# Expert owners read four at a time, and the last stage of a Mamba-plus-MoE kernel run six units ahead

## The diff under test

The owners are loaded four tiles at a time. In the last stage TensorE makes six ups before the first down, and stays six ahead; the product of silu and up is kept in the room of the unit's own transposed rows (which its up has read by then), so it needs no ring of four; mean, variance, spread and shift get a place per unit, so waits for a ring place fall away. ScalarE takes the roots of a pair ahead of the normalising of the pair before, VectorE the inverses of a pair after the second mix of the next pair (before: after the first mix of it), and GpSimd's plane additions run four units ahead of the shifts in place of three. The sizes of all operations stay as they are.

```diff
@@ -1424,7 +1424,7 @@
 FULL_TILES = (2 * (ROWS - T) - NE * (P - 1)) // P // BODY * BODY
 LOADS = 4
 LATE_TILES = SLOT_TILES - FULL_TILES
-OWNERS = 20
+OWNERS = 4
 OWNERS_AT = [*range(0, FULL_TILES, OWNERS), *range(FULL_TILES, SLOT_TILES, OWNERS)]
 BEST_TILE, AHEAD_TILE = 1, 6
 COLUMNS_TILE, SCATTER_TILE = 4, 9
@@ -1479,7 +1479,7 @@
         pad_rows = x1_t[:, PADS_ROOM:LAST].rearrange("p u k t -> p (u k t)")[:, 0:NE * ROW].rearrange("p (e f) -> p e f", e=NE)
         mixed_rows = x1_t[:].rearrange("p u k (h f) -> p u (k h) f", f=DM)
         before_rows = x1_t[:, BEFORE_ROOM:PADS_ROOM].rearrange("p u k t -> p (u k t)")[:, 0:TT * ROW].rearrange("p (t f) -> p t f", t=TT)
-        hidden = sb("hidden", [P, 4, T])
+        hidden = x1_t[:, :, 0]
 
         following = kept.following
         pad = sb("pad", [1, NE], U32)
@@ -1500,10 +1500,10 @@
         row = sb("row", [1, SLOT_TILES], U32)
         home = sb("home", [P, RING], U32)
         weight = sb("weight", [P, RING])
-        moe_mean_var = sb("moe_mean_var", [P, 4, TT, 2])
-        moe_stats = sb("moe_stats", [P, 4, TT, 6])
-        moe_spread = sb("moe_spread", [P, 4, TT])
-        moe_shift = sb("moe_shift", [P, 4, TT])
+        moe_mean_var = sb("moe_mean_var", [P, UNITS, TT, 2])
+        moe_stats = sb("moe_stats", [P, UNITS, TT, 6])
+        moe_spread = sb("moe_spread", [P, UNITS, TT])
+        moe_shift = sb("moe_shift", [P, UNITS, TT])
 
 
         NG = 6
@@ -1597,7 +1597,7 @@
         COLUMNS_BEFORE = 6
 
         FULL_AT, KEPT_AT, PADS_AT, LATE_AT = 12, 15, 16, 30
-        HALVES = UNITS - 4
+        LEAD, ENDING = 6, UNITS - 2
 
         block = ctx.enter_context(nc.Block())
 
@@ -1751,18 +1751,16 @@
                 nc.gpsimd.tensor_tensor(gathered[:, i % NG, 0], gathered[:, i % NG, 0], gathered[:, i % NG, 1], ALU.add).then_inc(planes_added, 1)
 
             def shift(i):
-                q = i % 4
                 pool.wait_ge(inverse, i + 1)
-                wait(pool, out_ready, (i - 3) * TT)
-                nc.gpsimd.tensor_tensor(moe_shift[:, q], moe_mean_var[:, q, :, 0], minus_one[:], ALU.mult).then_inc(shifted, 1)
+                nc.gpsimd.tensor_tensor(moe_shift[:, i], moe_mean_var[:, i, :, 0], minus_one[:], ALU.mult).then_inc(shifted, 1)
                 pool.wait_ge(shifted, 2 * i + 1)
-                nc.gpsimd.tensor_tensor(moe_shift[:, q], moe_shift[:, q], moe_spread[:, q], ALU.mult).then_inc(shifted, 1)
-
-            for i in range(3):
+                nc.gpsimd.tensor_tensor(moe_shift[:, i], moe_shift[:, i], moe_spread[:, i], ALU.mult).then_inc(shifted, 1)
+
+            for i in range(4):
                 add_planes(i)
             for i in range(UNITS):
-                if i + 3 < UNITS:
-                    add_planes(i + 3)
+                if i + 4 < UNITS:
+                    add_planes(i + 4)
                 shift(i)
 
         @block.scalar
@@ -1815,40 +1813,37 @@
 
             def gate(i):
                 act.wait_ge(up_ready, i + 1)
-                wait(act, down_ready, i - 3)
-                nc.scalar.activation(hidden[:, i % 4], g_ps[:, i % 2], ACT.Silu).then_inc(silu_ready, 1)
+                nc.scalar.activation(hidden[:, i], g_ps[:, i % 2], ACT.Silu).then_inc(silu_ready, 1)
 
             def root(i):
                 act.wait_ge(norm, (i + 1) * MOE_NORM)
-                wait(act, out_ready, (i - 3) * TT)
-                nc.scalar.activation(moe_spread[:, i % 4], moe_mean_var[:, i % 4, :, 1], ACT.Sqrt, bias=eps[:, 0:1]).then_inc(std, 1)
+                nc.scalar.activation(moe_spread[:, i], moe_mean_var[:, i, :, 1], ACT.Sqrt, bias=eps[:, 0:1]).then_inc(std, 1)
 
             def normalise(i):
-                q, rows = i % 4, mixed_rows[:, i]
+                rows = mixed_rows[:, i]
                 act.wait_ge(shifted, 2 * (i + 1))
                 for tt in range(TT):
-                    nc.scalar.activation(rows[:, tt], rows[:, tt], ACT.Identity, scale=moe_spread[:, q, tt:tt + 1],
-                                         bias=moe_shift[:, q, tt:tt + 1]).then_inc(out_ready, 1)
+                    nc.scalar.activation(rows[:, tt], rows[:, tt], ACT.Identity, scale=moe_spread[:, i, tt:tt + 1],
+                                         bias=moe_shift[:, i, tt:tt + 1]).then_inc(out_ready, 1)
                 act.wait_ge(out_ready, (i + 1) * TT)
                 act.dma_start(d["out"][i], rows).then_inc(out_stored, 16)
 
             act.wait_ge(made, MADE)
-            for i in range(4):
+            for i in range(LEAD):
                 gate(i)
-            for i in range(0, HALVES, 2):
-                gate(i + 4)
-                gate(i + 5)
+            for i in range(0, ENDING, 2):
+                if i + LEAD < UNITS:
+                    gate(i + LEAD)
+                    gate(i + LEAD + 1)
+                root(i)
+                root(i + 1)
                 if i > 0:
                     normalise(i - 2)
                     normalise(i - 1)
+            for i in range(ENDING, UNITS):
+                normalise(i - 2)
                 root(i)
-                root(i + 1)
-            normalise(HALVES - 2)
-            normalise(HALVES - 1)
-            root(HALVES)
-            for i in range(HALVES, UNITS):
-                if i + 1 < UNITS:
-                    root(i + 1)
+            for i in range(UNITS - 2, UNITS):
                 normalise(i)
 
         @block.tensor
@@ -1989,16 +1984,16 @@
                 wait(pe, mixed, i - 1)
                 for tt in range(TT):
                     at = slice(tt * P, (tt + 1) * P)
-                    one = nc.tensor.matmul(d_ps[i % 2][:, tt], hidden[:, i % 4, at], w_down[:, SHARED], start=True, stop=True)
+                    one = nc.tensor.matmul(d_ps[i % 2][:, tt], hidden[:, i, at], w_down[:, SHARED], start=True, stop=True)
                 one.then_inc(down_ready, 1)
 
-            for i in range(4):
+            for i in range(LEAD):
                 up(i)
             pe.wait_ge(y_ready, SLOT_TILES)
             for i in range(UNITS):
                 down(i)
-                if i + 4 < UNITS:
-                    up(i + 4)
+                if i + LEAD < UNITS:
+                    up(i + LEAD)
 
         @block.vector
         def _(dve):
@@ -2188,36 +2183,38 @@
             def gate_shared(i):
                 dve.wait_ge(silu_ready, i + 1)
                 dve.wait_ge(up_ready, i + 1)
-                V.tensor_tensor(hidden[:, i % 4], hidden[:, i % 4], u_ps[:, i % 2], ALU.mult).then_inc(hidden_ready, 1)
+                V.tensor_tensor(hidden[:, i], hidden[:, i], u_ps[:, i % 2], ALU.mult).then_inc(hidden_ready, 1)
 
             def mix(i):
-                q, rows = i % 4, mixed_rows[:, i]
+                rows = mixed_rows[:, i]
                 at = i * MOE_NORM
                 dve.wait_ge(down_ready, i + 1)
                 dve.wait_ge(planes_added, i + 1)
                 V.tensor_tensor(rows, d_ps[i % 2], gathered[:, i % NG, 0], ALU.add).then_inc(mixed, 1)
                 dve.wait_ge(mixed, i + 1)
                 for tt in range(TT):
-                    V.bn_stats(moe_stats[:, q, tt], rows[:, tt]).then_inc(norm, 1)
+                    V.bn_stats(moe_stats[:, i, tt], rows[:, tt]).then_inc(norm, 1)
                 for tt in range(TT):
                     dve.wait_ge(norm, at + tt + 1)
-                    V.bn_aggr(moe_mean_var[:, q, tt], moe_stats[:, q, tt]).then_inc(norm, 1)
+                    V.bn_aggr(moe_mean_var[:, i, tt], moe_stats[:, i, tt]).then_inc(norm, 1)
 
             def invert(i):
                 dve.wait_ge(std, i + 1)
-                V.reciprocal(moe_spread[:, i % 4], moe_spread[:, i % 4]).then_inc(inverse, 1)
-
-            for i in range(4):
+                V.reciprocal(moe_spread[:, i], moe_spread[:, i]).then_inc(inverse, 1)
+
+            for i in range(LEAD):
                 gate_shared(i)
             for i in range(UNITS):
                 mix(i)
-                if i + 4 < UNITS:
-                    gate_shared(i + 4)
-                if 2 <= i <= HALVES and i % 2 == 0:
+                if i + LEAD < UNITS:
+                    gate_shared(i + LEAD)
+                if i % 2 == 1 and 3 <= i < ENDING:
+                    invert(i - 3)
+                    invert(i - 2)
+                if i == ENDING:
                     invert(i - 2)
                     invert(i - 1)
-                if i > HALVES:
-                    invert(i - 1)
+            invert(ENDING)
             invert(LAST)
 
 
```

## The computation

```python
x = _layernorm(x + mamba(x))                      # most of the span; not touched by the change
router_logits = sigmoid(x @ gate_w + gate_b)
expert_values, expert_indices = top_k(router_logits, k=2)
expert_values = expert_values / sum(expert_values)
selected = mlp(x, experts[expert_indices])        # silu(x @ wg) * (x @ wu) @ wd, inner width 128
y = x + mlp(x, shared_wg, shared_wu, shared_wd) + sum(expert_values * selected)
out = _layernorm(y)
```

## Baseline

| what | before |
|---|---|
| median of three runs | 2795.64 us |
| the profiled execution | 2798.29 us, span 2796.2 us |
| mean granted TensorE clock | 0.962 |
| TensorE busy, 2600 to 2680 us, and 2700 to 2760 us | 77.70 of 80 us, 60.0 of 60 us |
| last stage, one unit on TensorE | up 3.43 us, down 1.73 us |
| last stage, one unit on VectorE | gate 0.65 to 0.69, mix 1.2, statistics 1.41, aggregation 0.36 us |
| last stage, one unit on ScalarE | silu 0.60, normalising 2.07 us, 2.6 to 2.8 us from one start to the next of a pair |
| last stage, one plane addition on GpSimd | 2.35 us |
| starts of the normalisings from 2758 us on | 2758.21, 2760.85, 2768.53, 2771.22, 2776.14, 2778.88, 2782.52, 2785.43, 2788.32, 2791.09 |

### Profiler output for the unedited kernel

How to read it: one execution, slowest core, us unless ns; L and a number is a source line. 1 busy time by engine, 2 the same in 40 slices (tenths; PEclk the granted TensorE clock), 3 DMA queues, 4 the chain that set the end, 5 groups by cost and what they waited for, 6 DMA issues and landing times. The chain is left out here.

```text
span 2796.2 us, 37204 instructions
## 1 busy us (share of the span) xinstructions
PE 2552.1 (91%) x9666; PEld 1453.1 (52%) x9666; DVE 2294.0 (82%) x3736; ACT 1831.7 (66%) x3659; POOL 2289.3 (82%) x2129
## 2 busy tenths in 40 slices
PE   6889999999999998989898999999999988799997
PEld 2445454545445454545454545454545445488864
DVE  3889898989899898989898989898989979754555
ACT  5576766767685867676767676676767574355537
POOL 1889898979898988989898979898989898565654
PEclk8999999999999999999999999999999989899998
DMA  3233343433333333343433333333333333477666
GB/s 86 94 103 118 100 125 100 128 97 121 108 115 115 106 106 115 112 113 115 109 117 110 115 98 125 100 128 96 121 107 115 117 106 119 172 221 228 197 198 224
DMA packets 249004, 349.64 MB, mean 125 GB/s; under 512 B 75863, under 2 KB 123611, under 8 KB 248412
## 3 DMA queue, kind: packets, MB, share of 16 engines
q1 hardware_dynamic: 230892, 294.08, 35.6%
q0 software_dynamic: 15600, 44.79, 4.5%
q10 hardware_dynamic: 2304, 8.39, 0.8%
HBM read 288.72 MB, written 58.45 MB: 124 GB/s over the span
## 5 line engine op out<-in xcount | busy, mean ns | idle before, releaser
L685 POOL TENSOR_TENSOR hc<-h,c_rep 128x512 f32<-128x512 f32 x832 | 1054.2, 1273 | 160.6 <-PE y_ps L1040 78.8
L1040 PE MATMUL y_ps<-hc,dg_inv 128*128 128x512 f32 x1664 | 869.9, 616 | 26.5 <-POOL hc L685 23.4
L668 POOL TENSOR_TENSOR h<-x_conv,b_rep 128x512 f32<-128x512 f32 x640 | 808.6, 1272 | 87.9 <-DVE h L1233 43.8
L1233 DVE TENSOR_TENSOR_SCAN h<-a_ps,carry,h 128x512 f32<-128x512 f32 x640 | 807.3, 1272 | 12.4 <-ACT score L836 10.5
L778 ACT ACTIVATE a_ps<-dt,a_mat 128x512 f32<-128x512 f32 x640 | 436.7, 685 | 482.2 <-DVE h L1233 468.2
L1062 PEld LDWEIGHTS g_ps<-b_steps,x_conv_rows 128*128 128x128 f32 x3072 | 408.9, 198 | 276.6 <-issue 276.6
L1217 DVE SCALAR_TENSOR_TENSOR h<-a_ps,h 128x512 f32<-128x512 f32 x640 | 429.9, 672 | 72.1 <-ACT a_ps L778 65.5
L1062 PE MATMUL g_ps<-b_steps,x_conv_rows 128*128 128x128 f32 x3072 | 428.7, 284 | 44.3 <-DVE h L1241 17.5
L1040 PEld LDWEIGHTS y_ps<-hc,dg_inv 128*128 128x128 f32 x1664 | 291.8, 194 | 311.7 <-issue 202.7
L778 ACT ACTIVATE h<-dt,a_mat 128x512 f32<-128x512 f32 x384 | 269.9, 712 | 2.3 <-POOL hc L685 1.5
L1115 PE MATMUL work<-room 128*128 128x512 f32 x512 | 250.0, 593 | 1.9 <-ACT room L906 1.1
(11 more groups left out here) (268 smaller groups left out, 3582.2 us busy)
## 6 DMA issues: line engine op xcount, KB each, us to landing
c_rep<-bc_rows SPq DMA_DIRECT2D x512, 256.0 KB, 3.4
b_rep<-bc_rows SPq DMA_DIRECT2D x320, 256.0 KB, 3.7
gathered<-slot_rows SPq DMA_DIRECT2D x144, 129.5 KB, 2.4
gathered<-y_planes SPq DMA_DIRECT2D x32, 512.0 KB, 6.6
x_t<-in_x_t SPq DMA_DIRECT2D x16, 512.0 KB, 5.0
x_tok<-in_x_tok SPq DMA_DIRECT2D x16, 512.0 KB, 4.8
out<-x_t ACTq DMA_DIRECT2D x16, 512.0 KB, 3.3
x_t_rows<-y_gated SPq DMA_DIRECT2D x15, 512.0 KB, 5.7
```

The lines of the kernel that those rows point to most:

```text
L668: nc.gpsimd.tensor_tensor(h[:, i % SLOTS, e], x_conv[:, u[1] % 2, chunk(i, e)], b_rep[:, n % BS], ALU.mult).then_inc(u_ready, 1)
L685: nc.gpsimd.tensor_tensor(hc[:, i % HCS, e], h[:, i % SLOTS, e], c_rep[:, i % CS], ALU.mult).then_inc(hc_pool, 1)
L1040: nc.tensor.matmul(y_ps[:, e], by, hc[:, i % HCS, e], start=first_one, stop=(i % HALF == HALF - 1)).then_inc(summed, 1)
L1233: nc.vector.tensor_tensor_scan(slot, a_ps[:, e], slot, before_it, ALU.mult, ALU.add).then_inc(scanned, 1)
```

## Expected

TensorE was taken to set the expert stage's pace, and the order on ScalarE to be what counts in the changed last stage. Some 10 us gained against 8.5 lost gave 2794 us, between 2786 and 2801.

## Measured

Run time stayed within half a per cent, down by 0.17%.

The changed kernel takes 2792.48 us (median of 22 runs, 2787.41 to 2797.67), the kernel before, run beside it, 2798.18 us (22 runs). The ratio is 0.9983, with a 95% interval from 0.9976 to 0.999: 0.17% faster, about 4.8 us by the ratio (the two medians lie 5.7 us apart), clear of noise and inside the 0.3% either way that the prediction held for likeliest.

What follows compares the result with a forecast made beforehand.

Steps and rivals of the forecast that it cites:

- Short loads hide, long ones don't: Expert stage: loads of four owners hide behind queued matmuls; 8 us gone, about 1 at first load, 1 to 2 of half clock.
- A ring through VectorE sets the last stage's pace: Last stage: silu, gate, mix, second gate, inverses, shift bring the next normalising at 12.3 us, 2 us more per pair.
- The sum of the last stage: Last stage: three slower pairs, then six mixes and eight normalisings; last normalising near 2800, before 2791.09; some 8.5 us lost.
- the delay of the first mix: Last stage: TensorE's work stays the same, so six ups ahead only delay the first mix, by 6.9 us.
- The way to the other side: Last stage: ring doesn't bind, tail shortens by 3 us, kernel takes 2783 us; faster by over 0.3% had chance 0.21.

## Looking back

### Why the prediction was right

The main cause of the outcome is that a gain of some 12 us, in the expert stage and just ahead of it, was half undone by a loss of 5.5 us in the last stage. With the owners loaded by fours and nothing else the kernel took 0.9962 of the time before (interval 0.9948 to 0.9976); with the new last stage and nothing else 1.0022 (1.0012 to 1.0032); with both 0.9983 (0.9976 to 0.999), 2792.48 us against 2798.18.

**Short loads hide, long ones don't: right, and a little too small.** The prediction put the stalls behind loads of twenty registers at 8 us, the first load at 1 and the low clock after them at 1 to 2, some 10 in all. The traces show 11.8 us. Of them 1.7 us lie ahead of the first tile, where the first load fell from 1.57 to 0.53 us; the other 10.1 are the expert stage's. There the stalls behind the loads fell from 8.4 to 0.3 us (8.1 gained), TensorE's busy time from 240.8 to 238.1 us for the same matmuls (2.7 gained), and a new wait for VectorE gave 0.7 back. In the kernel with nothing but the short loads the two parts are 1.9 and 10.7 us, 12.6 together. The clock's part can be read at the longest stall of the kernel before. TensorE stood idle for 2.00 us up to 2547.60; over 2543 to 2553 us the granted clock was 0.83, a mean of its two levels (2.4 and 1.2 GHz), and the four matmuls of an up-projection that take 1.03 us elsewhere took 1.79 and then 1.26:

```profile
2547.60 0.30 PE L1934 MATMUL banks<-ident,gathered 128*128 128x128 f32 x1 [2.00 <-issue]
2547.74 0.38 PE L1919 MATMUL banks<-ident,gathered 128*128 128x128 f32 x2
2547.95 1.79 PE L1928 MATMUL banks<-w_up,gathered 128*128 x4
...
2551.03 1.26 PE L1928 MATMUL banks<-w_up,gathered 128*128 x4
...
2552.89 1.03 PE L1928 MATMUL banks<-w_up,gathered 128*128 x4
```

(This is the timeline of TensorE before the change, with start and duration in us.) From 2547.95 to 2552.89 us two tiles took 4.94 us, where two take 3.25 at the full clock: 1.7 us, inside the 1 to 2 that the prediction gave it. The traces fit this account: ahead of a load the sequencer has already handed some matmuls to the engine; a load shorter than that reserve costs nothing, a longer one its excess. The six loads of 1.56 to 2.41 us were each followed by a stall shorter than the load by 0.4 us, and loads of 0.33 us by none. In the changed kernel the longest load inside the stage, 0.95 us, left 0.26 us of idle time, and others of up to 0.62 us left none, so the reserve isn't the same at every load; no run varied the length of a load by itself. The Trainium skill's page "Advanced Engine Details and Errata", section "Engine Queue Depths", gives TensorE a queue of 64 instructions; the hidden loads of 0.33 us agree with a reserve there, and no run here measures its depth in instructions.

**A ring through VectorE sets the last stage's pace: right in its mechanism, a little too long.** The prediction followed one pair's normalising through the silu table load, the silu, the gate, a mix with its statistics, a second gate, the inverses and the shift to the next pair's normalising, and put it at 12.3 us. It took 11.95, and TensorE's pair 10.32. Counted from the pair's first normalising, the mix began 7.76 us in (the prediction had 7.7), the second gate 10.61 (10.7), the inverses 11.18 (11.4) and the next normalising 11.95 (12.3). So most of the difference is in the last steps, where durations were added: the inverses began 0.57 us behind the start of a gate that lasts 0.66. That the new order puts a mix into this ring, and that it costs time, was shown by putting the old order of roots and inverses back with the six ups ahead kept: the pairs came every 10.32 us again, and the last stage fell from 109.5 to 106.3 us. The kernel then took 0.9974 of the time before (0.9962 to 0.9985), which the timed runs alone can't tell from the changed kernel. That run moved the roots and the inverses together, and either move lets a pair's normalising wait for the next pair's second mix: the inverses stand behind it on VectorE, and a root on ScalarE waits for its statistics (it ended at 2744.76 us, and the normalising began at 2745.68). An estimate from these rows is that the roots' place alone would still leave a turn of 11.95 - 0.92 = 11.0 us; no run separates the two. Of the ring's time, 1.28 us is a load of ScalarE's table for the silu; a second one of the same length, for the roots, falls beside the mix and costs the ring nothing. The Trainium skill's page "ScalarE: Activation LUTs", section "What ACT_TABLE_LOAD costs", states about 1283 ns for the load; the trace agrees.

**The sum of the last stage: its size was off.** This is the step of the prediction that missed. It made 8.5 us lost from that ring, from six mixes of 3 us, eight normalisings of 2.7 us and the roots between them; 5.5 were lost. Counted from the first shared up, the last normalising started 2782.65 - 2678.3 = 104.4 us in, where the prediction's sum had it near 107.7 (2800 less 2692.3). Up to the fourth pair the sum came out, by two misses that cancel: it had that pair near 78.9 us in (35.0 before the change, 6.9 of delay, three turns of 10.3 with 2 more each), and it began at 79.3. Its three turns were shorter, 35.6 us together, not 36.9. But the first normalising came 8.7 us later than before the change, not 6.9, because the new order sets a table load of 1.28 us and a pair of roots of 0.49 us ahead of it; the prediction gave that nothing. The excess lies behind the fourth pair, where the sum leaves some 29 us to the last normalising, and the trace shows 2782.65 - 2757.62 = 25.0 in nine steps of 2.5 to 3.2 us. The mixes, one every 3.0 us, run beside the normalisings there, and a root lengthens a step by only 0.2 us at the end (2.69 and 2.68 us with one, 2.49 and 2.48 without). The first row is the first normalising before the change (its first up began at 2692.2 us), the others are the changed kernel's (first up at 2678.3):

```profile
2727.25 2.06 ACT L1830 ACTIVATE x_t<-x_t,moe_shift,moe_spread 128x256 f32<-128x256 f32 x4
```

```profile
2720.33 1.28 ACT L1820 ACT_TABLE_LOAD   x1
...
2721.62 0.49 ACT L1820 ACTIVATE moe_spread<-moe_mean_var,eps 128x4 f32<-128x4 f32 x2
...
2722.02 2.06 ACT L1826 ACTIVATE x_t<-x_t,moe_shift,moe_spread 128x256 f32<-128x256 f32 x4
...
2757.62 2.08 ACT L1826 ACTIVATE x_t<-x_t,moe_shift,moe_spread 128x256 f32<-128x256 f32 x4 [0.92 <-POOL moe_shift L1757]
```

**Where the delay of the first mix shows.** The prediction called it a delay of 6.9 us and gave it no price of its own. With the old order kept and six ups ahead, the last stage is still 2.3 us longer than before; with the new order, six ahead cost 0.9 us over four ahead (109.5 against 108.6). So of the 5.5 us about 3.2 are the order's and 2.3 stay with the rest of the change, when the order is put back first; the two overlap, and the other way round it is 4.6 and 0.9. In the first count the 2.3 us also hold the plane additions that run four ahead, which no run put back.

**The way to the other side did not come.** The prediction's rival, a time of 2783 us, had the ring not binding, since silu is six ups ahead. An up can be done long before its silu: one ended at 2735.2 us, and its silu began at 2740.25, because on ScalarE's list it stands behind the normalising of an earlier pair. VectorE waited 4.5 to 4.9 us for it each turn. The lead of ups did not help an engine that was held by its own list.

Net, the prediction had 10 less 8.5; the traces have 11.8 less 5.5, and the timed runs 4.8 us. Both misses go the same way, 1.8 and 3.0 us, so they add up: the forecast was a gain of some 1.6 us (2794 against 2795.64), and the gain is about three times that. That the measured 2792.48 us lies only 1.5 us from 2794 is in part luck, as the kernel before took 2798.18 us in the runs beside it, 2.5 us more than in the three runs that the forecast started from. What the prediction had right is that two large terms nearly cancel, and what each comes from; the size of what is left it did not have.

### What to carry to other kernels

- Split a change that touches two stages and time each part alone: here one part is worth 0.38% by itself, and the other takes more than half of it back.
- Where engines hand units round in a ring, follow one unit's operation through each engine's list back to itself, add the starts (not the durations), and compare the turn with the pace of the busiest engine. Moving the roots ahead of a normalising and the inverses behind a mix lengthened a turn from 10.32 to 11.95 us though no operation grew.
- Load registers in small groups from the sequencer of a busy engine: what matters is not how many loads there are but whether one of them outlasts the work already handed over, here some 0.4 us of it.

### What the runs showed of the hardware

- A load of four registers from SBUF took 0.33 us in TensorE's sequencer, one of twenty mostly 1.56 to 1.57 us and up to 2.41. An estimate from the two medians is (1.56 - 0.33) / 16, 0.08 us per register, with next to nothing fixed; I had expected a larger fixed part. The Trainium skill's page "DMA: Bandwidth & Descriptors", section "Latency and other measured facts", gives a `tensor_load` a floor of about 600 ns; the measured 0.33 us is below it, and the measurement decides here.
- Six loads of twenty registers in a busy stream of matmuls left TensorE idle for 1.15 to 2.00 us each, always 0.4 us less than the load itself; loads of 0.33 us left no gap.
- The faster expert stage met a wait that it hadn't had. VectorE waited for stores to the planes for 4.6 us in four places (0.2 us in one before), and for 2.7 us in two in the kernel with the owners alone. TensorE waited once for VectorE, between 2492 and 2500 us, in every kernel with short loads: 0.7 us in the changed one, 0.9 with the short loads alone, 1.9 with the old order put back and 1.8 with four ups ahead; with long loads no such wait stands there. So up to 1.9 us of the gain can go back there. That the stores cause TensorE's wait was not tested.
